# Key biases made between the keys and divided on GpSimd, 22 tiles of maxima ahead of the first score, and no zero products beside the turning

## The edit

The job `kbias` moves from behind the four key jobs to between the second and the third, and waits there for both halves of the cross product. Its split leaves VectorE (`split_first`, index 2) for a new GpSimd job `split_kb` with a semaphore of its own, which uses part of `v3v` as scratch; the late split of the queries follows it on GpSimd and waits for the last key split only. The three zero products before the turning go, those behind the opening's maxima are 6 rather than 10, and the opening has 11 steps of two tiles rather than 10; `tiles_before` uses `2 * OPENING_STEPS`.

```diff
-FIRST_WARMING, WHILE_SPLIT, WARMING, KEEPING_WARM, WHILE_NORM = 8, 3, 10, 4, 8
+FIRST_WARMING, WARMING, KEEPING_WARM, WHILE_NORM = 8, 6, 4, 8
...
-OPENING_STEPS = 10
+OPENING_STEPS = 11
...
-                 ("k", 1), ("k", 2), ("k", 3), ("kbias", 0), ("split_first", (1, 0)), ("split_first", (1, 1)),
-                 ("split_first", (2, 0)), ("prepare_late", 0), ("q", 1), ("split_late", 0), ("store_part", (0, 0)),
+                 ("k", 1), ("kbias", 0), ("k", 2), ("k", 3), ("split_first", (1, 0)), ("split_first", (1, 1)),
+                 ("split_kb", 0), ("prepare_late", 0), ("q", 1), ("split_late", 0), ("store_part", (0, 0)),
...
-        chain = [("max_split", 0), ("warm", WHILE_SPLIT), ("max_rows", 0)] if step == TILES else []
+        chain = [("max_split", 0), ("max_rows", 0)] if step == TILES else []
...
                     elif kind == "kbias":
-
+                        if seg.opening:
+                            pe.wait_ge(S["row_read"], seg.after("row", ("bd", 1)))
...
+                    elif kind == "split_kb":
+
+                        v, part, r = val[2], parts[2], v3v[0:KB_ROWS, 0:HALF]
+                        pool.wait_ge(S["score_read"], seg.after("score", ("kbias", 0)))
+                        alone(pool)
+                        then(nc.gpsimd.tensor_copy(part[:, 0, :], v[:]))
+                        then(nc.gpsimd.tensor_tensor(r, v[:], part[:, 0, :], ALU.subtract))
+                        then(nc.gpsimd.tensor_copy(part[:, 1, :], r))
+                        nc.gpsimd.tensor_tensor(part[:, 2, :], r, part[:, 1, :], ALU.subtract).then_inc(S["kb_split"], 1)
...
-                        pool.wait_ge(S["parts_split"], seg.after("split", ("split_first", (2, 0))))
+                        pool.wait_ge(S["parts_split"], seg.after("split", ("split_first", (1, 1))))
...
-                        sp.wait_ge(S["parts_split"], seg.after("split", ("split_first", (2, 0)) if seg.opening
-                                                               else ("split", 2)))
+                        if seg.opening:
+                            sp.wait_ge(S["kb_split"], seg.after("kb_split", ("split_kb", 0)))
+                        else:
+                            sp.wait_ge(S["parts_split"], seg.after("split", ("split", 2)))
```

More of the change, by code:

```diff
@@ L63 @@
     "split_late": {"split": 1, "pool_step": 3},
+    "split_kb": {"kb_split": 1, "pool_step": 3},
     "prepare": {},
@@ L103 @@
 }
-NAMES = ("score", "row", "pv", "saved", "x", "split", "stored0", "stored1", "stored2", "stored3", "kb_stored", "loaded0", "loaded1", "loaded2", "loaded3",
+NAMES = ("score", "row", "pv", "saved", "x", "split", "kb_split", "stored0", "stored1", "stored2", "stored3", "kb_stored", "loaded0", "loaded1", "loaded2", "loaded3",
          "staged", "max_split", "turned", "copied", "max_stored", "shift0", "shift1", "resid", "resid_bo", "ln_stats", "ln1", "x1_b2", "out",
@@ L417, in build @@
              ("w_first", "w_rest", "zeros_ready", "cleared", "v_zeroed", "prepared", "score_filled", "score_read", "row_filled", "row_read",
-              "pv_done", "attn_saved", "x_loaded", "parts_split", "group0_stored", "group1_stored",
+              "pv_done", "attn_saved", "x_loaded", "parts_split", "kb_split", "group0_stored", "group1_stored",
               "group2_stored", "group3_stored", "kb_stored", "group0_loaded", "group1_loaded",
@@ L888, in job @@
                         which, half = i
-                        rows = KB_ROWS if which == 2 else P
                         cols = slice(HALF * half, HALF * (half + 1))
-                        v, part, r = val[which][:, cols], parts[which][:, :, cols], rest[0:rows, cols]
-                        source = (("q", half), ("k", 2 * half + 1), ("kbias", 0))[which]
+                        v, part, r = val[which][:, cols], parts[which][:, :, cols], rest[:, cols]
+                        source = (("q", half), ("k", 2 * half + 1))[which]
                         dve.wait_ge(S["score_read"], seg.after("score", source))
```

## The computation

```python
q, k, v = split(x @ Wq.T + bq), split(x @ Wk.T + bk), split(x @ Wv.T + bv)
cross_kv = cross(k @ Wks.T + bks, v @ Wvs.T + bvs)
scores = (q @ k.T + (q @ Wqs.T + bqs) @ cross_kv.T) * temp
x = layernorm(x + (softmax(scores) @ v) @ Wo.T + bo)
x = layernorm(x + relu(x @ W1 + b1) @ W2 + b2)
```

## Where the time went without the edit

| what | value |
|---|---|
| time, median of 3 runs | 789.66 us (789.31 to 790.18) |
| profiled execution: its own time, its span | 791.15 us, 789.3 us |
| mean granted clock of TensorE | 0.979 |
| busy share: TensorE, VectorE, ScalarE, GpSimd | 95%, 82%, 82%, 28% |
| chain that ended last: TensorE, VectorE, issue | 80%, 11%, 3% |
| first product of the maxima, start | 27.20 us |
| first score product, start | 54.94 us |

### Profiler output for the unedited kernel

The page is one execution under the profiler, slowest core; times in us unless marked ns, Lnnn a source line. Parts: engine busy times, 40 slices in busy tenths (PEclk is TensorE's granted clock), DMA queues, the critical chain, the costliest instruction groups (busy, mean ns, idle before and its releaser), DMA issues.

```text
span 789.3 us, 17626 instructions
## 1 busy us (share of the span) xinstructions
PE 753.4 (95%) x6286; PEld 224.7 (28%) x6289; DVE 650.3 (82%) x702; ACT 645.2 (82%) x1265; POOL 218.9 (28%) x344
## 2 busy tenths in 40 slices
PE   8499999999999999999999999999999999999996
PEld 3012222232222223332232223233232223222334
DVE  6688999789898888889888988889898988989214
ACT  4016999899988998889988998899988898888972
POOL 3300211063131432354123341354014220313032
PEclk9569999999999999999999999999999999999999
DMA  3626000034334000124344000124334000100000
GB/s 127 137 43 152 3 3 3 18 76 94 68 65 99 4 1 5 30 51 91 77 82 101 3 3 3 31 45 90 73 65 103 2 4 4 30 4 3 4 27 15
DMA packets 29512, 36.20 MB, mean 46 GB/s; under 512 B 8081, under 2 KB 18193, under 8 KB 29425
## 3 DMA queue, kind: packets, MB, share of 16 engines
q1 hardware_dynamic: 29424, 35.08, 20.5%
HBM read 18.94 MB, written 16.12 MB: 44 GB/s over the span
## 4 chain that ended last, share of the span: by engine, by line
PE 80%; DVE 11%; issue 3%; ACT 3%; DMA 2%; SPq 0%; DVEq 0%; POOLq 0%; POOL 0%; ACTq 0%
PE pv_bank L513 29%; PE score_bank L476 28%; DVE neg_max L971 9%; PE score_bank L522 7%; PE score_bank L683 4%; PE row_bank L495 3%; ACT probs L815 2%; PE score_bank L606 2%; PE pv_bank L616 1%; PE score_bank L664 1%; DMA stacked_max<-max_row 1%; PE score_bank L573 1%; DVE stats L852 1%; PE pv_bank L712 0%; PE score_bank L646 0%
## 5 line engine op out<-in xcount | busy, mean ns | idle before, releaser
L971 DVE TENSOR_REDUCE neg_max<-row_bank 128x1 f32<-128x1024 f32 x512 | 606.6, 1218 | 89.6 <-PE row_bank L495 85.4
L815 ACT ACTIVATE probs<-score_bank 128x512 f32<-128x512 f32 x1024 | 551.4, 597 | 71.2 <-issue 50.5
L495 PE MATMUL row_bank<-k_op,q_op 51*128 51x512 bf16 x1024 | 318.6, 391 | 16.9 <-DMA k_op<-stacked_kb 8.2
L476 PE MATMUL score_bank<-q_op,k_op 54*128 54x512 bf16 x1024 | 311.3, 382 | 6.9 <-ACT probs L815 4.7
L513 PE MATMUL pv_bank<-probs,v_cur 128*32 128x256 f32 (+1 forms) x2776 | 291.2, 491 | 0.9
L476 PEld LDWEIGHTS score_bank<-q_op,k_op 54*128 54x128 bf16 x1024 | 66.9, 93 | 291.7 <-ACT probs L815 254.8
L513 PEld LDWEIGHTS pv_bank<-probs,v_cur 128*32 128x32 f32 x2776 | 54.7, 108 | 130.1 <-issue 79.4
L1044 POOL CAST max_parts<-neg_max 128x16 bf16<-128x16 f32 x32 | 6.3, 198 | 257.7 <-DVE neg_max L971 257.7
L495 PEld LDWEIGHTS row_bank<-k_op,q_op 51*128 51x128 bf16 x1024 | 64.7, 94 | 44.2 <-DVE neg_max L971 33.2
L1085 POOL TENSOR_TENSOR pre_ln<-y_raw,x_b 128x128 f32<-128x128 f32 x28 | 12.9, 461 | 116.2 <-ACT y_raw L795 116.2
L764 ACT ACTIVATE max_row<-pv_bank 128x128 bf16<-128x128 f32 x32 | 9.1, 283 | 31.2 <-PE pv_bank L578 31.2
(11 more groups left out here) (134 smaller groups left out, 428.4 us busy)
## 6 DMA issues: line engine op xcount, KB each, us to landing
k_op<-stacked_k SPq DMA_DIRECT2D x32, 192.0 KB
q_op<-stacked_q SPq DMA_DIRECT2D x30, 192.0 KB
stacked_q<-q_parts SPq DMA_DIRECT2D x15, 192.0 KB, 2.3
stacked_k<-k_parts SPq DMA_DIRECT2D x15, 192.0 KB, 3.0
xT<-x_t SPq DMA_DIRECT2D x4, 512.0 KB, 6.3
resid_in<-x SPq DMA_DIRECT2D x8, 256.0 KB, 3.0
stacked_q<-q_parts SPq DMA_DIRECT2D x15, 128.0 KB, 2.7
stacked_k<-k_parts SPq DMA_DIRECT2D x15, 128.0 KB, 3.1
```

The source lines that it names most:

```text
L476: nc.tensor.matmul(bank[:], k_op[rows, 2 * g + pair, c * P:(c + 1) * P], q_op[rows, 2 * g + pair, qh * HALF:(qh + 1) * HALF], start=True, ...
L495: mm = nc.tensor.matmul(half_of(bank, kh), q_op[r:r + KB, 2 * g + pair, q0:q0 + P], half_of(k_op[r:r + KB, 2 * g + pair], kh), start=True, ...
L815: nc.scalar.activation(probs[:, c % PROBS_RING, hh, :], bank[:], ACT.Exp).then_inc(S["score_read"], 1)
L971: nc.vector.tensor_reduce(neg_max[:, unit % 2, hh, t:t + 1], bank[:], AX_X, ALU.max, negate=True).then_inc(S["row_read"], 1)
```

## A guess before measuring

Maxima run at VectorE's pace, the first eight steps stand on two reductions, and TensorE bounds the rest from the ninth. +1.1 - 2.0 + 0.3, about -0.6 us, gives 789.0 us, range 787.3 to 790.8.

## Timing with the edit

The edit hardly moved the run time (+0.35%).

| what | after |
|---|---|
| time, median of 8 runs | 792.34 us (791.82 to 793.09) |
| kernel before beside it, median of 8 runs | 789.68 us (789.14 to 790.18) |
| ratio to before, 95% interval | 1.0035 (1.0024 to 1.0046) |
| profiled execution: its own time, its span | 793.09 us, 791.3 us |
| mean granted clock of TensorE | 0.974 |

A forecast was written before the change was run, and what follows sets the result against it.

The forecast's parts named there:

- the start: Opening, GpSimd: the key biases' split can start near 15.7 us, beside the key split, and end near 19.6.
- its -0.8: Opening: the earlier bias split and store take 0.8 us off the start of the maxima.
- its own sum of -0.6 us: Whole kernel: +1.1 for the first score, -2.0 for the first eight steps, +0.3 for a slower first step or two.
- The estimate of 3.95 us: Opening: length of the key biases' split on GpSimd, from a split of this width running 21.78 to 25.73.
- its strongest adverse way: Opening: GpSimd and VectorE hold each other up while splitting; biases about 1.5 us later; slower by over 0.2% got 0.11.
- 1 us by the clock: Added cost of TensorE's later clock rise if GpSimd and VectorE hold each other up: 1 us.
- Its figure of 791.3 us: Kernel time if both splitting engines hold each other up and the later clock costs 1 us more.
- The first score later: End of the opening: first score product moves from 54.94 to about 56 us, 1.1 us later.
- 2.0 us back from the first eight steps: First eight steps: 10 tiles instead of 12, two reductions hidden, four products of 0.22 us gone; 2.0 us off.
- the items between the 2.4 us of the added tiles: Before the first score: seven zero products fewer and VectorE gaps of 1.3 and 1.5 us filled, against 0.5 for the clock.
- the two reductions, of 0.96 and 1.23 us: First eight steps: VectorE reductions the chain stands on, which an advance of two tiles should hide.
- the clock in its sign: Opening, TensorE: small gaps between added tiles may raise its clock 1 to 2 us later; charged 0.5 us.

## Afterwards

### Why the prediction was wrong

**The main cause.** The kernel is 0.35% slower (2.8 us, 1.9 to 3.6) because the split of the key biases, on the chain of waits to the first maxima, went from VectorE to GpSimd. With that split alone put back on VectorE, and all the rest of the change kept, the kernel took 1.0001 of the time before (0.9991 to 1.0011). With the split on GpSimd kept and the other part of the change undone (11 steps of maxima rather than 10, and fewer zero products: the maxima part), it took 1.0028 (1.0018 to 1.0039).

**The step that failed** was the start: the forecast had the GpSimd split "start near 15.7 us, beside the key split, and end near 19.6", and took 0.8 us off the start of the maxima. It started at 19.43 us and ended at 23.34, against 21.33 for VectorE before, and the maxima began 2.12 us later, not 0.8 earlier. The data were there at 15.62. What held GpSimd was a wait ahead of all its jobs: it needs seven preparations by VectorE, and the last (`ident_b`, the identity in bf16) stood behind the key splits in VectorE's order. The trace of before named it: GpSimd's first instruction of the opening had 13.72 us of idle time that ended on `ident_b`. The prediction rested on that row for its duration and passed over its release. With +2.1 in the place of its -0.8, its own sum of -0.6 us becomes +2.3 us, inside the measured 1.9 to 3.6.

**The duration was right, its comparison was not made.** The estimate of 3.95 us held (3.91 us). VectorE takes 2.30 us for the same four steps (19.03 to 21.33 before). Starting 0.4 us later than VectorE did (19.43 against 19.03) and taking 1.6 us longer makes the 2.0 us. The Trainium skill, "GPSIMD Engine Reference", section "8. Key points", puts VectorE at about twice GpSimd's speed for elementwise work; here the ratio of the two splits, each of two casts and two subtractions, is 1.7 (3.91 to 2.30 us).

**The early start would not have paid either.** With the last preparations moved ahead of the keys, GpSimd started at 15.62 us, but the kernel was still slower than before, 1.0016 (1.0006 to 1.0025). The two engines took turns: VectorE's subtraction of two SBUF operands went from 0.69 to 1.53 us beside GpSimd, the bias split lasted 4.66 us, and the key split ended 1.8 us later, so that the biases were ready 1.05 us earlier than in the kernel before, but their store, queued behind that of the keys, went out 0.84 us later. The prediction named this as its strongest adverse way and priced it at 1.5 us on the key biases and 1 us by the clock. In the changed kernel itself it played no part: VectorE had finished its key split at 19.04 us, before GpSimd began. Its figure of 791.3 us came near the truth by another mechanism, and its terms do not add up to it: 789.0, plus 2.3 for biases 1.5 us later in place of 0.8 earlier, plus 1, is 792.3.

**The first score later, and given back.** The forecast had the extra tiles of maxima move the first score to about 56 us, which is 1.9 us for this part once its 0.8 us of earlier start are left out, then 2.0 us back from the first eight steps. How much it took for each of the items between the 2.4 us of the added tiles and that 1.9 it does not say. The maxima part alone put the first score at 56.91 us, 1.97 us later, and the first save of a unit's output at 84.0 us, as before: in these single executions, given back in full. It took 0.9992 of the time before (0.9983 to 1.0002). In the changed kernel the two reductions, of 0.96 and 1.23 us, are no longer waited for. This sum was right in its total, and the clock in its sign but not in its size. Forecast 1 to 2 us later, the full clock came about 4 us later with the maxima part alone (0.51 over 54 to 58 us, 1.00 from 58), and in the changed kernel it was still 0.50 between 58 and 60 us, where it had been 1.00 from 54 us on. That this cost nothing that the ratio shows may be partly luck: no run separates the clock from the zero products that were taken out.

**The new place of the bias products**, between the keys, cost next to nothing: it pushed the last key activation on ScalarE back by 0.84 us (from 15.36 to 16.20 us), but VectorE was still busy with the first key half until 16.45, so the second half began 0.12 us later (16.70 against 16.58).

### What to carry to other kernels

Before moving work to an idle engine, read what ended that engine's idle time and not only how long it was idle: an engine that waits at the head of its program cannot start early, wherever its new job stands. Here that row stood among those read, with 13.72 us of idle time ended by `ident_b`. Then compare the durations on both engines for the same shape; on a path with nothing beside it, the slower engine loses the difference. And if the two engines are GpSimd and VectorE working from SBUF, look at the start and length of each instruction in the overlap before counting it as parallel.

Work moved ahead of a landmark costs at the landmark and may be paid back behind it; compare at the first point that lies behind both, and by many runs, since one profiled execution can be off by a good part of the effect (here by 1.5 us, beside an effect of 2.8).

### What the runs showed of the hardware

- Beside GpSimd instructions that read SBUF, VectorE's two-input subtraction of 128x512 f32 took 1.52 to 1.53 us against 0.69 us alone, and a GpSimd cast of 48x512 1.05 us against 0.60 us. VectorE's casts of 128x512 beside a GpSimd cast took 0.50 and 0.71 us against 0.43. All of these fit the rest of the other engine's instruction plus the engine's own time alone, less 0.13 to 0.15 us. The waiting instruction looks longer in the profile, and not later.
- GpSimd's cast of 48 partitions and its cast of 128 partitions took the same 0.60 us, and so did its subtractions at 1.15 us: fewer partitions save nothing there.
- The granted clock of TensorE stayed at half (0.50, 1.2 GHz) through the maxima, at 5.19 us busy of 6.00, and in the changed kernel also over 58 to 60 us, all of it busy, after stretches with small gaps (3.57 us busy of 4.00 from 54 to 58). In the kernel before TensorE was busy all of 50 to 54 us, and the clock was 1.00 from 54 on.
- With the same products in the same order, the granted clock was 1.00 from 57 us on in one execution (the changed kernel with VectorE's last preparations ahead of the keys, maxima from 27.91 us on) and from 61 us on in another (the changed kernel itself, maxima from 29.32 on): 1.4 us between the starts of the maxima, about 4 us between the rises.
- Four zero products took 1.63 us on the chain where the clock was mostly half, and 0.97 us at the full one.
